# A recommendation tower on one core: steps reordered, the pair relayout through a scratch in DRAM, gathers unrolled, an end of its own

**Profile.** One profiled execution on the slowest core, in us unless ns is written; L12 is line 12 of the kernel. 1 busy time (PEld: TensorE's weight loads), 2 busy tenths in 40 slices (PEclk: granted clock), 3 DMA queues, 4 the chain that ended last, 5 costly groups with the idle time before them and its releaser, 6 DMA issues.

```text
span 608.9 us, 21126 instructions
## 1 busy us (share of the span) xinstructions
PE 536.3 (88%) x7518; PEld 468.3 (77%) x7518; DVE 456.9 (75%) x1472; ACT 443.4 (73%) x1882; POOL 405.4 (67%) x447
## 2 busy tenths in 40 slices
PE   2478878999999979998889979999799999999876
PEld 1367667888887968888778968979688888889665
DVE  4387789888897868799587866979588888798511
ACT  1476878887887768788668857888587888798432
POOL 5777777777777777777777777777775777700120
PEclk9986999999999979999899998999799999999899
DMA  7311222222222222323122221222222222201010
GB/s 227 99 25 30 40 58 41 57 36 45 51 46 48 49 51 39 59 36 59 31 46 52 42 57 30 47 49 45 53 37 54 36 43 51 46 16 21 18 29 1
DMA packets 72453, 28.96 MB, mean 48 GB/s; under 512 B 60205, under 2 KB 65293, under 8 KB 72111
## 3 DMA queue, kind: packets, MB, share of 16 engines
q0 software_dynamic: 13664, 13.79, 12.0%
q1 hardware_dynamic: 58704, 13.93, 11.2%
HBM read 21.89 MB, written 0.01 MB: 36 GB/s over the span
## 4 chain that ended last, share of the span: by engine, by line
PE 42%; POOL 23%; issue 12%; SPq 9%; DVE 6%; ACT 4%; DMA 2%; another core or an unknown queue 0%; POOLq 0%; DVEq 0%; ACTq 0%
POOL emb L352 23%; PE p_y L512 11%; SPq L323 9%; PE p_out L424 8%; PE p_y L523 7%; PE p_mlp L546 6%; PE p_z L485 4%; PE p_emb L383 2%; PE p_mlp L465 2%; DVE y0s L901 2%; ACT y0sq L689 2%; DMA zs<-zt 1%; DVE nbuf L917 1%; PE p_out L395 1%; DMA emb<-in_rows,idx_sb 1%
## 5 line engine op out<-in xcount | busy, mean ns | idle before, releaser
L352 POOL DMA_INDIRECT emb<-in_rows,idx_sb x416 | 395.8, 951 | 125.0 <-issue 123.6
L512 PE MATMUL p_y<-mix_sb,y0s 105*128 105x128 f32 x1024 | 149.7, 290 | 16.9 <-issue 12.2
L901 DVE SCALAR_TENSOR_TENSOR y0s<-p_y,r_sb,gs_sb 104x128 f32<-104x128 f32 x512 | 144.2, 345 | 4.5
L512 PEld LDWEIGHTS p_y<-mix_sb,y0s 105*128 105x128 f32 x1024 | 130.4, 199 | 21.7 <-issue 13.9
L689 ACT ACTIVATE y0sq<-p_y 104x128 f32<-104x128 f32 x512 | 134.6, 281 | 14.6 <-PE p_y L523 7.2
L884 DVE TENSOR_REDUCE v_sb<-y1sq 128x16 f32<-128x512 f32 x128 | 87.2, 682 | 49.8 <-ACT y1sq L682 44.9
L689 ACT ACTIVATION_READ_ACCUMULATOR y0sq<-p_y 104x1 f32 x512 | 108.5, 212 | 0.4
L682 ACT ACTIVATE y1sq<-p_y 128x512 f32<-128x512 f32 x128 | 77.5, 606 | 40.3 <-PE p_y L512 39.1
L917 DVE TENSOR_TENSOR nbuf<-p_y,r_sb 128x512 f32<-128x512 f32 x128 | 88.5, 691 | 0.0
L523 PE MATMUL p_y<-ws_hi,emb_hi 128*104 128x256 f32 x256 | 85.4, 334 | 1.9 <-DVE emb_lo L790 1.8
L546 PE MATMUL p_mlp<-top_in,w_sb 128*128 128x128 f32 x600 | 76.5, 279 | 1.4 <-ACT top_in L676 1.2
(11 more groups left out here) (98 smaller groups left out, 730.4 us busy)
## 6 DMA issues: line engine op xcount, KB each, us to landing
emb<-in_rows,idx_sb POOLq DMA_INDIRECT x416
zs<-zt SPq DMA_DIRECT2D x251, 16.0 KB
zs<-zt SPq DMA_DIRECT2D x186, 8.0 KB
dense_x<-in_dense SPq DMA_DIRECT2D x16, 128.0 KB, 2.5
top_in<-in_dense SPq DMA_DIRECT2D x16, 128.0 KB
wl_raw<-in_wl_pairs SPq DMA_DIRECT2D x1, 1280.0 KB, 6.1
w_sb<-in_w SPq DMA_DIRECT2D x1, 1280.0 KB, 9.2
w_sb<-in_w SPq DMA_DIRECT2D x1, 512.0 KB, 10.3
```

The source lines that it names most:

```text
L352: nc.gpsimd.indirect_dma_start(emb[b][:, i, h, :], None, rows, bass.IndirectOffsetOnAxis(ap=idx[:, b, blk:blk + 1], axis=0),).then_inc(row ...
L512: last = nc.tensor.matmul(p_y1[m][:, g * P:(g + 1) * P], y0s[m][:, g, :], mix_sb[:].rearrange("r j p -> r (j p)"), start=True, stop=True)
L901: last = nc.vector.scalar_tensor_tensor(y0s[m][0:ROWS, g, :], p_y0[m][0:ROWS, g * E:(g + 1) * E], r0[:, m, g:g + 1], gs_sb[:], ALU.mult, A ...
```

**Old kernel.**

- Time, median of 3 runs (lowest to highest): 614.0 us (610.15 to 615.57)
- Span of the profiled execution: 608.9 us
- PE busy: 536.3 us (88%)
- DVE busy: 456.9 us (75%)
- ACT busy: 443.4 us (73%)
- POOL busy: 405.4 us (67%)
- Mean granted TensorE clock: 0.963
- First gather issued, last gather ended on POOL: 4.4 us, 532.6 us

**Reference program.**

```python
# B = 2048, 26 tables of rows of 64, E = 128, PROJ = 32
e = stack([tbl_n[ids[:, n]] for n in range(26)], axis=1)      # gathers
x = layer_norm(dense @ Wd.T, gd, bd)
y = layer_norm(einsum('bnd,ed->bne', e, Ws), gs, bs)          # y0
y = einsum('bne,pn->bep', y, Wsi)                             # y1, the mixing
y = swapaxes(layer_norm(y, gsi, bsi), 1, 2)
T = concatenate([x[:, None, :], y], axis=1)                   # 33 x 128 per sample
Z = einsum('bnd,bmd->bnm', T, T)
z = layer_norm(Z[:, TRIL_I, TRIL_J] @ Wl.T, gl, bl)[:, :384]
h = concatenate([z, dense], axis=1)
h = relu(h @ W_top1 + b_top1)
h = relu(h @ W_top2 + b_top2)
return h @ W_top3
```

**Patch.**

- Order of a step: y0 of chunk s, y1 of chunk s-1 (was s-2), Z of chunk s-2 (was s-3), with the layers behind laid before and behind Z.
- Wl of tile t runs at k = 6 and 7 of tile t+1 and k = 0 of tile t+2 (was k = 0 to 2 of tile t+2), its top1 at k = 3 to 5 of tile t+2 (was 5 to 7); the split of `zs` is at k = 4 and 5 (was 6 and 7).
- `gs`, the weight of the first LayerNorm, leaves the scaling of y0 (four operations become one over 104 x 512) and is applied to y1 by its partition; the bias `bs` is divided by it, with a floor for tiny weights.
- The relayout of a tile goes through a scratch in DRAM: 4 writes, a wait, 7 reads. The last tile moves straight, as before, over three queues.
- POOL and SP programs are unrolled; the small `gate` operation ahead of each tile's gathers is gone.
- The last tile has its own end, chunk by chunk, with ACT and DVE sharing it.

```diff
             for t in range(TILES):                       # POOL, unrolled
-                pool.wait_ge(gate_set, 1)
-                pool.wait_ge(gate_passed, at_least(t))
-                nc.gpsimd.tensor_tensor(gate[:, 1:2], gate[:, 0:1], gate[:, 0:1], ALU.add).then_inc(gate_passed, 1)
+                pool.wait_ge(idx_ready, t + 1)
...
                                                             # SP
-                        for j in range(QUAD):
-                            sp.dma_start(zs[1 - b][row:row + n_p * n_q, cc, 32 * j:32 * j + 32],
-                                         zt[1 - b][32 * j + p0:32 * j + p0 + n_p, q0:q0 + n_q, :]
-                                         ).then_inc(zs_in[1 - b][part], 16)
+                    for j in range(QUAD):
+                        sp.dma_start(scratch[1 - b][:, :, 32 * j:32 * j + 32], zt[1 - b][32 * j:32 * j + 32, :, :]
+                                     ).then_inc(z_out[1 - b], 16)
+                    sp.wait_ge(z_out[1 - b], (it + b) * (16 * QUAD))
+                    for p0, n_p, q0, cc, row in PAIR_PARTS:
...
+                        sp.dma_start(zs[1 - b][row:row + n_p * n_q, cc, :],
+                                     scratch[1 - b][p0:p0 + n_p, q0:q0 + n_q, :]).then_inc(zs_in[1 - b][part], 16)
...
                                                             # PE, a step, behind y0 of chunk s
+                if is_chunk(s - 1):
+                    m = (k - 1) % 2
+                    pe.wait_ge(y0s_ready, at_least(s))
+                    pe.wait_ge(n_ready, at_least(s - 2))
+                    for g in range(GPC):
+                        last = nc.tensor.matmul(p_y1[m][:, g * P:(g + 1) * P], y0s[m][:, g, :],
+                                                mix_sb[:].rearrange("r j p -> r (j p)"), start=True, stop=True)
+                    last.then_inc(y1_ready, 1)
+                if exists(t):
+                    before_z(it, b, k)
+                if is_chunk(s - 2):
+                    z_matmul(s - 2, k)
+                if not exists(t):
+                    before_z(it, b, k)
+                behind_z(it, b, k)
...
                                                             # ACT, a step
                 if is_chunk(s - 2):
+                    act.wait_ge(v1_ready, at_least(s - 1))
+                    nc.scalar.activation(sd1[:], v1[:], ACT.Sqrt, bias=eps[:], scale=1.0 / PROJ
+                                         ).then_inc(sd1_ready, 1)
...
+                if is_chunk(s - 1):                       # behind the four squares of y0 and their root
+                    m = (k - 1) % 2
+                    act.wait_ge(y1_ready, at_least(s))
+                    nc.scalar.activation(y1sq[:].rearrange("e s p -> e (s p)"), p_y1[m][:], ACT.Square,
+                                         scale=gs_out[:]).then_inc(sq_ready, 1)
                 if is_chunk(s - 2):
+                    z_copy(it, b, k)
...
+                if k in (4, 5) and earlier(t - 1):
+                    zs_split(it, b, k - 4)
...
                                                             # DVE, a step: nbuf of s-2, y0s of s, sums of s-1
+                    nc.vector.scalar_tensor_tensor(nbuf[m][:, :, 0:PROJ],
+                                                   p_y1[m][:].rearrange("e (s p) -> e s p", p=PROJ), gs_out[:],
+                                                   r1[:].unsqueeze(2).to_broadcast([P, SLOTS, PROJ]),
+                                                   ALU.mult, ALU.mult).then_inc(n_ready, 1)
...
-                    for g in range(GPC):
-                        last = nc.vector.scalar_tensor_tensor(y0s[m][0:ROWS, g, :], p_y0[m][0:ROWS, g * E:(g + 1) * E],
-                                                              r0[:, m, g:g + 1], gs_sb[:], ALU.mult, ALU.mult)
-                    last.then_inc(y0s_ready, 1)
+                    nc.vector.tensor_tensor(y0s[m][0:ROWS], p_y0[m][0:ROWS].rearrange("r (g e) -> r g e", e=E),
+                                            r0[:, m, :].unsqueeze(2).to_broadcast([ROWS, GPC, E]), ALU.mult
+                                            ).then_inc(y0s_ready, 1)
...
                                                             # the last tile's transfers, by chunk of zs
+LAST_MOVES = [(part, j) for part in sorted(PAIR_PARTS, key=lambda part: part[3]) for j in range(QUAD)]
+LAST_QUEUES = ["pool", "sp", "pool", "act", "sp", "pool", "sp", "pool"]
...
             def last_tile():                              # PE's part of it, begun
+                for cc in range(ZQ):
+                    n = P if cc < PAIR_CHUNKS else EXTRA
+                    pe.wait_ge(last_lo_ready, cc + 1)
+                    for z, w in ((zs_hi, wl_hi), (zs_hi, wl_lo), (zs_lo, wl_hi)):
+                        last = nc.tensor.matmul(p_out[:], z[0:n, cc, :], w[0:n, cc, :],
...
```

More of the change, by code:

```diff
@@ L24 @@
 EPS = 1e-5
+GAIN_MIN = 1e-18
 TILES = BATCH // P
@@ L52 @@
 ZS_PARTS = [(0, 3), (3, ZQ)]
[L53 to L57, removed]
+ZS_READS = [sum(lo <= cc < hi for _, _, _, cc, _ in PAIR_PARTS) for lo, hi in ZS_PARTS]
+WL_STEPS = {0: (0, 1, 2), 1: (3,), 2: (4, 5)}
+LAST_MOVES = [(part, j) for part in sorted(PAIR_PARTS, key=lambda part: part[3]) for j in range(QUAD)]
+LAST_QUEUES = ["pool", "sp", "pool", "act", "sp", "pool", "sp", "pool"]
+LAST_ON = {name: [m for i, m in enumerate(LAST_MOVES) if LAST_QUEUES[i % len(LAST_QUEUES)] == name]
+           for name in ("sp", "act", "pool")}
+LAST_COUNT = {name: [16 * sum(part[3] == cc for part, _ in moves) for cc in range(ZQ)] for name, moves in LAST_ON.items()}
+LAST = TILES - 1
 TOP1_PAIRS = [(mo, kc) for mo in range(TOP1 // P) for kc in range(ZK + DK)]
-TOP1_STEPS = {5: TOP1_PAIRS[:7], 6: TOP1_PAIRS[7:14], 7: TOP1_PAIRS[14:]}
+TOP1_STEPS = {3: (TOP1_PAIRS[:2], TOP1_PAIRS[2:6]), 4: (TOP1_PAIRS[6:9], TOP1_PAIRS[9:14]),
+              5: (TOP1_PAIRS[14:16], TOP1_PAIRS[16:])}
 def at_least(count):
@@ L173, in dlrm_tower @@
         last_top1 = p_y0 + p_y1
+        last_zt = [p_emb, p_z, p_out]
+        last_top2 = [p_emb, p_z]
+        scratch = [nc.dram_tensor(f"z_pairs{b}", [PROJ, ZCOLS, P], F32, kind="Internal").ap() for b in range(2)]
         def c(name, i=0, p0=0, p1=P):
@@ L207, in dlrm_tower @@
         zs_in = [[sem(f"zs_in{b}_{part}") for part in range(2)] for b in range(2)]
-        last_z_in = [sem(f"last_z_in{part}") for part in range(2)]
+        z_out = [sem(f"z_out{b}") for b in range(2)]
+        last_z_in = {name: [sem(f"last_z_{name}{cc}") for cc in range(ZQ)] for name in LAST_ON}
+        last_hi_ready = sem("last_hi_ready")
+        last_lo_ready = sem("last_lo_ready")
+        last_zn_ready = sem("last_zn_ready")
+        last_z_tp = sem("last_z_tp")
+        last_z_t_act = sem("last_z_t_act")
+        last_z_t_dve = sem("last_z_t_dve")
+        last_top1_mm = sem("last_top1_mm")
+        last_h1_act = sem("last_h1_act")
+        last_h1_dve = sem("last_h1_dve")
+        last_top2_mm = sem("last_top2_mm")
+        last_h2_act = sem("last_h2_act")
+        last_h2_dve = sem("last_h2_dve")
         dense_x_in = [sem(f"dense_x_in{b}") for b in range(2)]
@@ L260, in is_chunk, with earlier, last_move @@
             return 0 <= s < TILES * CHUNKS if isinstance(s, int) else True
-        def finishes(t):
-            return exists(t) and not (isinstance(t, int) and t == TILES - 2)
         def is_last(t):
-            return isinstance(t, int) and t == TILES - 1
+            return isinstance(t, int) and t == LAST
+        def earlier(t):
+            return exists(t) and not is_last(t)
+        def last_move(queue, moves, name):
+            for (p0, n_p, q0, cc, row), j in moves:
+                n_q = PAIR_Q if cc < PAIR_CHUNKS else 2
+                queue.dma_start(zs[LAST % 2][row:row + n_p * n_q, cc, 32 * j:32 * j + 32],
+                                zt[LAST % 2][32 * j + p0:32 * j + p0 + n_p, q0:q0 + n_q, :]
+                                ).then_inc(last_z_in[name][cc], 16)
         def walk(engine, pair):
@@ L289, in _ @@
             sp.dma_start(col[:], cols).then_inc(weights_in, 16)
-            sp.dma_start(gs_sb[:], gs_rows).then_inc(weights_in, 16)
-            for b in range(2):
-                sp.dma_start(y0s[b][ROWS:MIX_K], bs_row).then_inc(weights_in, 16)
+            sp.dma_start(gs_row[:], gs_rows[0:1]).then_inc(weights_in, 16)
+            sp.dma_start(gs_col[:], gs_rows[0:1].rearrange("o e -> e o")).then_inc(weights_in, 16)
+            sp.dma_start(bs_raw[:], bs_row).then_inc(weights_in, 16)
             sp.dma_start(pick_p_sb[:], pick_p).then_inc(picks_in, 16)
@@ L298, in _ @@
             sp.dma_start(w2_sb[:], w2).then_inc(top_weights_in, 16)
+            sp.wait_ge(bias_ready, 1)
+            for b in range(2):
+                sp.dma_start(y0s[b][ROWS:MIX_K], bs_sb[:]).then_inc(bias_in, 16)
             sp.wait_ge(mix_sum_ready, 1)
@@ L313, in tile @@
                     sp.dma_start(ids_raw[:, b, :], ids[t + 2]).then_inc(ids_in[b], 16)
```

(220 more changed lines are left out.)

179 lines of the change are left out of this document (72 added, 107 removed).

**Estimate beforehand.** The prediction took PE to bind, almost level with POOL's gathers, and summed 614 - 15 (PE's idle time in the middle) - 17 (the end) = 582 us, with a range of 563 to 602 us.

**Outcome.** The kernel now needs 1.0% more time.

The changed kernel takes 620.4 us (614.95 to 623.51, 15 runs); the kernel before took 615.1 us in the same runs. The ratio is 1.0105, 95% interval 1.0074 to 1.0135: slower by 1%, where 582 us had been forecast. The profiled execution has a span of 616.5 us, before 608.9 us.

The account below looks back on a forecast made before the run.

Parts of the forecast that it names:

- Four scalings become one, some 0.5 us shorter on the way from y0 to y1: DVE's scaling of y0: four operations of 345 ns become one of perhaps 700 ns, about 0.5 us in each of 128 steps.
- PE stands idle 32 us in the middle, half of it comes back: Middle of the kernel: PE keeps closer to its busy time, winning 15 us, half of its 32 us idle.
- the 30.7 us: PE in the middle: claimed busy 30.7 of every 33 us, with its work unchanged by the change.
- The end brings 17 us: From 555 us on: last Wl, top1 and top2 piece by piece, shared by ACT and DVE, less left over; 17 us won.
- The way to the other side that was named, a late trip through DRAM: Split of `zs`: ACT stands 3 us in each of 15 tiles, adding 45 us, to 627 us; chance of slower 0.04.
- POOL sets a floor of 32.5 us a tile: POOL's gathers: 26 of 1.25 us each limit a tile to 32.5 us, however closely PE keeps to its work.
- PE binds: Middle of the kernel: PE is the limit, about a tile behind the gathers when they stop, 76 us following the last gather.

**Why the prediction was wrong.**

The prediction took 15 us from the middle, 17 us from the end and nothing for the new order of a step, and came to 582 us; measured are 620.4 us against 615.1 us before. The main cause of the measured outcome is where the change puts the splitting of newly gathered embeddings, a term that the sum did not have. In every odd step PE transposes a batch, ACT makes the high part and DVE the low part `emb_lo`, and y0 of the next step needs both. The change set this behind y0, its four squares, root and scaling. PE then waited 43.3 us in all for `emb_lo`, before 1.8 us, and a tile took 33.6 us instead of 32.3 us. (These tiles are plain ones near the end, without a turn of the loop.) With only these lines put ahead again the changed kernel took 603.2 us instead of 620.4 us, the wait fell to 1.6 us and a tile to 32.5 us. With only these lines put behind, the kernel before rose from 615.1 us to 625.5 us; there most of the loss stood at the turns of the loop, and why is open. So the rest of the change did make the kernel faster, by 1.3% (ratio 0.9873), and this placement turned that into a loss of 1%. The Trainium skill, page "PSUM — Partial Sum Buffer", section "Engine vs sequencer instructions", says that the queues of ScalarE and VectorE are strictly first in, first out; the trace agrees: in the step at 304 us the high part was ready at 305.63 us, but DVE began `emb_lo` at 306.12 us, behind the scaling of y0, and ACT's high part itself followed only behind squares and root.

Point by point:

- "Four scalings become one, some 0.5 us shorter on the way from y0 to y1": the size was about right (4 x 345 ns, after 692 ns, DVE busy down by 29 us), but a plain tile did not become shorter by it: with the splitting put ahead again it took 32.5 us, before 32.3 us. In the change itself the new order gave the time away again through `emb_lo`. The prediction counted what the step lost and did not follow the order in which each engine now takes its work. What the shorter scaling is worth alone, no run shows.
- "PE stands idle 32 us in the middle, half of it comes back" is the step that failed: from tile 0 to tile 15 the change took 6.5 us more instead of 15 us less. Nearly half of that idle time, 15 us, was no slack between the engines but stood at the turns of the loop: four gaps of PE of 3.6 to 3.9 us. With a lower clock besides (0.91 to 0.95 over such a tile, 1.00 over plain ones) tiles with a turn took 36.6 to 38.3 us. The change keeps the loop in PE, ACT and DVE. With the loop written out in the changed kernel and nothing else, it took 601.1 us, 19.3 us less. The averages over stretches of 33 us had mixed turns with plain tiles, and those, at 32.3 us on average at the end (tiles 12 to 15), were already at the gathers' 32.5 us. Nor were the 30.7 us PE's work for a tile: counted from tile to tile, PE was busy 31.9 us of 34.3 on average.
- "The end brings 17 us": it brought 1.0 us (33.3 to 32.3 us after the last copy into `zt`, the buffer of a tile's pairs), and the last tile itself took 3.2 us longer. The last Wl does not wait for its transfers: it waits for top1 and top2 of tile 14, which stand ahead of it on PE, as before. From there to the end it took 16.6 us, before 16.8 us. Before, the first six of its 18 matmul passes had run ahead of that top2; now all 18 stand behind it and take 4.5 us, where the other twelve took 3.0 us; and the 24 passes of the last top1 took 4.50 us (clock 0.68 from 608 to 612 us) instead of 2.94 us (clock 1.00). That gave away what the pieces won. ACT's own four transfer issues made PE wait 3.4 us, and PE's clock stood at 0.50 where before it was 1.00. With these issues moved to the other queues the end was 29.8 us in the trace, with the clock at 0.50 all the same; the whole time, 616.1 us, was not clear of noise. The Trainium skill, page "DMA: Bandwidth & Descriptors", section "Issuing engines are not separate DMA queues", says that issuing from several engines saves only the time of issuing. The trace agrees: SP's issues at the end took 6.35 us, and 8.93 us when it took over ACT's four, while those held ACT, which had work, for 3.3 us.
- The way to the other side that was named, a late trip through DRAM, did not happen: ACT never waits for a transfer ahead of the split of `zs`, where before it had waited 15.1 us. A gather took 946 ns, before 951 ns, beside 22.0 MB instead of 13.9 MB on SP's queue.
- "POOL sets a floor of 32.5 us a tile" was right, and PE's own work lies just below it: with the splitting put ahead again and the loop written out the kernel took 584.4 us, with tiles of 32.4 to 33.1 us and PE busy 32.0 to 32.3 of 33 us. There tile 15 follows tile 0 after 490.2 us both in the gathers and in the first copies into `zt`, so PE goes at the pace of the gathers. That this lies near 582 us is luck: it takes the loop written out, which the change does not do, and comes by other terms than those of the sum, from tile 0 to tile 15 490 us instead of 515 us before, 4.6 us at the start, and next to nothing from the end (32.6 us instead of 33.3 us).
- "PE binds" holds only in part. In the kernel before PE waited 11.0 us for gathered rows, in its first 200 us, while POOL up to its last gather stood idle for less than 10 us beside its own gaps. From the first turn of the loop on PE did not wait for rows any more: it had fallen behind the gathers there.

**What to carry to other kernels.**

When the order of a step is changed, write down for each engine what now stands ahead of the operand that the next step needs first; a shorter operation can be lost again if that operand moves behind it. Before idle time of a bottleneck is counted as winnable, find where it stands: here nearly half of it stood at four turns of a loop, and plain tiles were already near the floor that another engine sets. Ahead of a long serial end, look which engine issues the transfers: here four issues held up a small copy on ACT, and PE behind it, for 3.4 us. Work cut into pieces at the end gains little if it is also moved behind something longer.

**What the runs showed of the hardware.**

- A turn of the loop, whose body is two tiles (about 67 us), left PE idle for 2.7 to 3.9 us, nearly always with no engine to wait for, and made a tile of the changed kernel 4.8 us longer, with a clock of 0.91 to 0.96 over that tile; written out, the same code had no such gap and a clock of 1.00. The Trainium skill, page "Runtime: NRT & Kernel Launch", section "Instruction fetch mechanics", says that a taken branch to code outside the fetched window forces a fetch before work goes on, while straight code hides it. The gaps fit this, with up to 3.05 us at a turn of the changed kernel and none without the loop; the fetch itself no run here shows.
- At the end, with PE busy 0.95 of 4 us and then 2.40 of 4 us, the granted clock was 0.50, the lower of the two levels (1.2 of 2.4 GHz); the 40 matmul passes behind that took 6.15 us, with the clock back at 0.81 on average from 592 to 596 us, and 4.73 us in the kernel before, with a clock of 1.00.
